# The experts' second inner half moves from VectorE to ScalarE

## Chip, core and metric

One core of one Trainium2 chip. The metric is the device time of one execution in microseconds, as the median of several runs. Lower is better.

## What is computed

Two decoder layers over 128 sequences of 64 tokens, 128 channels each. The last block, the one that the change touches, is a mixture of eight experts of which each token uses two:

```
logits = x_flat @ gate_W
gates = jax.nn.softmax(logits, axis=-1)
tk_g, tk_i = jax.lax.top_k(gates, TOP_K)
tk_g = tk_g / (jnp.sum(tk_g, axis=-1, keepdims=True) + 1e-08)
cw = jnp.sum(jax.nn.one_hot(tk_i, E, dtype=x.dtype) * tk_g[..., None], axis=1)
out = x_flat
for e in range(E):
    h = jax.nn.relu(x_flat @ W1[e] + b1[e])
    out = out + cw[:, e:e + 1] * (h @ W2[e] + b2[e])
```

`x_flat` is the block's input in rows of 128; `W1[e]` is 128 by 256, so `h` is 256 wide and is handled in two halves of 128. Ahead of it stand a Mamba-like block, a pointer attention, a quantized feed-forward block (its inner layer with Gelu is 512 wide), a double self-attention and a cross-attention.

## The kernel before

The 8192 tokens are cut into 16 groups of 512 (`groups`), each as four tiles of 128 tokens (`T`). Each group passes three chains: `chain_a` (Mamba block, pointer attention, quantized feed-forward), `chain_b` (self-attention) and `chain_c` (cross-attention, experts). Every engine runs its own program. In the steady part, step `i` works on chain A of group `i`, chain B of group `i-1` and chain C of group `i-2` at the same time; each chain is a Python generator that yields at labelled places, and a string of letters per engine (`ORDER`) says which chain takes its next piece on that engine. So the order on each engine is fixed by hand, the same in each of the 14 steady steps, and an engine that waits in one chain holds up the other two behind it. After the last step a drain runs chains B and C, and then chain C of the last group runs alone.

The experts are the last part of chain C. TensorE does `up(e)` for expert `e`: three fp16 matmuls of 512 columns (L1880, L1881, L1882) into bank 0 of the PSUM tensor `PC` for the first half of the inner layer, then three into bank 1 for the second, each half with a `w1_ps` of its own. One engine per half adds the bias, takes the ReLU and writes `hid` (named room_hidden in the profile): ScalarE the first (L1435, `hid_act`), VectorE the second (L1212, `hid_dve`). TensorE starts `up(e+1)` in a bank when the half of `e` in it is read, and multiplies `hid` by the second weights (L1908, 16 matmuls) when both halves and the accumulator are ready. VectorE then adds the product, weighted, to `acc` (L1225, four instructions).

Around it on the same engines, from the other chains: the quantized feed-forward of chain A (TensorE L1655 into `PA`, VectorE L1000, ScalarE's Gelu L1343 after a load of its table, VectorE's row maximum L1005, ScalarE's scaling L1347, VectorE L1011, TensorE's transposes L1663), and the attention of chain B (VectorE L1051, ScalarE's copy of the shift L1374, TensorE L1732 and L1742, ScalarE's exponentials L1378, TensorE L1775). Two of them wait for one another in both directions: TensorE's fourth L1655 goes into the bank that VectorE's second L1000 has read, and in chain A the step ends with VectorE's sum L1020, from which chain B and, over SyncE's loads, the next chain A go on.

Of the kernel before, what the change touches and what calls it, by code (L numbers as in the profile page):

```python
# [10 lines left out]
ALU = mybir.AluOpType  # L11
ACT = mybir.ActivationFunctionType
# [12 lines left out]
E = 8  # L25
# [70 lines left out]
def program(nc, a, out, groups=GROUPS):  # L96
    ctx = ExitStack()
    with ctx:
        def sb(name, shape, dt=fp32):
            return ctx.enter_context(nc.sbuf_tensor(name, shape, dt))  # L100

        def sem(name):
            return ctx.enter_context(nc.semaphore(name))
# [3 lines left out]
        PC = ctx.enter_context(nc.psum_tensor("PC", [P, 3, 512], fp32))  # L107
# [69 lines left out]
        mb1 = sb("mb1", [P, 2 * E])  # L177
# [55 lines left out]
        hid = part("hidden", 0, [2, 2, N])  # L233
# [110 lines left out]
        def sig(name):  # L344

            if name not in s:
                s[name] = sem(name)
            return s[name]

        def tile(t):  # L350
            return slice(t * P, t * P + P)
# [285 lines left out]
        def _(v):  # L637
# [450 lines left out]
            def chain_c(i):  # L1088
# [115 lines left out]
                for e in range(E + 1):  # L1204
                    yield f"X{e}"
                    if e == 0:
                        v.wait_ge(sig("xh_ready"), i * T + T)
                    if e < E:
                        v.wait_ge(sig("w1_ps"), i * 16 + 2 * e + 2)
                        if e >= 2:  # L1210
                            v.wait_ge(sig("w2_ps"), i * 8 + e - 1)
                        v.tensor_scalar(hid[:, e % 2, 1, :], PC[:, 1, :], mb1[:, 2 * e + 1:2 * e + 2], 0.0, ALU.add,  # L1212
                                        ALU.max).then_inc(sig("hid_dve"), 1)
                    if e < E:
                        yield f"X{e}"
                    if e == 0:
                        v.wait_ge(sig("b2_ps"), i + 1)
                        v.tensor_tensor(acc[:, :, :], acc[:, :, :], PC[:, 2, :].rearrange("p (t d) -> p t d", t=T),
                                        ALU.add).then_inc(sig("acc"), 1)
                    else:  # L1220
                        v.wait_ge(sig("w2_ps"), i * 8 + e)
                        for t in range(T):
                            if t == 0:
                                v.wait_ge(sig("acc"), i * 8 + e)
                            ins = v.scalar_tensor_tensor(acc[:, t, :], PC[:, 2, t * P:t * P + P], cwt[:, t, e - 1:e],  # L1225
                                                         acc[:, t, :], ALU.mult, ALU.add)
                            if e == E:
                                ins.then_inc(sig("out_ready"), 1)
                        if e < E:
                            ins.then_inc(sig("acc"), 1)  # L1230
# [7 lines left out]
            for i in range(2, groups):  # L1238
                interleave(ORDER["vector"], {"A": chain_a(i), "B": chain_b(i - 1), "C": chain_c(i - 2)})
            interleave(ORDER["drain_vector"], {"B": chain_b(groups - 1), "C": chain_c(groups - 2)})  # L1240
            alone(chain_c(groups - 1))


        @block.scalar
        def _(act):
# [143 lines left out]
            def chain_c(i):  # L1389
# [40 lines left out]
                for e in range(E):  # L1430
                    yield f"X{e}"
                    act.wait_ge(sig("w1_ps"), i * 16 + 2 * e + 1)
                    if e >= 2:
                        act.wait_ge(sig("w2_ps"), i * 8 + e - 1)
                    act.activation(hid[:, e % 2, 0, :], PC[:, 0, :], ACT.Relu, bias=mb1[:, 2 * e:2 * e + 1]).then_inc(sig("hid_act"), 1)  # L1435

            head = chain_a(0)
            until(head, "A11")
# [13 lines left out]
        def _(pe):  # L1452
# [326 lines left out]
            def chain_c(i):  # L1779
# [95 lines left out]
                def up(e):  # L1875
                    for c_ in range(2):
                        if e >= 1:
                            pe.wait_ge(sig(("hid_act", "hid_dve")[c_]), i * 8 + e)
                        hi, lo = mw1h[:, e, P * c_:P * c_ + P], mw1l[:, e, P * c_:P * c_ + P]
                        mm(PC[:, c_, :], hi, bhh[:, :], start=True, stop=False)  # L1880
                        mm(PC[:, c_, :], hi, bhl[:, :], start=False, stop=False)  # L1881
                        mm(PC[:, c_, :], lo, bhh[:, :], start=False, stop=True).then_inc(sig("w1_ps"), 1)  # L1882
# [14 lines left out]
                for e in range(E):  # L1897
                    yield f"X{e}"
                    if e + 1 < E:
                        up(e + 1)  # L1900
                    yield f"X{e}"

                    pe.wait_ge(sig("hid_act"), i * 8 + e + 1)
                    pe.wait_ge(sig("hid_dve"), i * 8 + e + 1)
                    pe.wait_ge(sig("acc"), i * 8 + e + 1)
                    for t in range(T):
                        for c_ in range(2):
                            ins = mm(PC[:, 2, tile(t)], hid[:, e % 2, c_, tile(t)], mw2[:, 2 * e + c_, :], start=(c_ == 0), stop=(c_ == 1))  # L1908
                    ins.then_inc(sig("w2_ps"), 1)
# [41 lines left out]
```

## Time and profile before

| | us |
|---|---|
| median of 3 runs | 2515.18 |
| lowest, highest | 2514.28, 2519.87 |
| the profiled execution | 2514.34 |
| its span in the trace | 2512.5 |
| TensorE busy | 2141.3 (85%) |
| VectorE busy | 1885.7 (75%) |
| ScalarE busy | 1150.1 (46%) |
| GpSimd busy | 459.8 (18%) |
| mean granted TensorE clock | 0.909 |

Times in the trace count from the start of the span. The device time of the profiled execution is 1.84 us more than its span. Busy shares are means over the whole span; which engine sets the time at a place is read from the chain of waits there, which follows the work that ended last back through whatever released it. The granted clock is TensorE's: 1.00 is 2.4 GHz and 0.50 is 1.2 GHz, and a value between the two is the mean of a stretch in which it was both.

### The profile page before, as it was taken

How to read it: one execution, taken by the hardware profiler on the slowest of the kernel's cores; microseconds unless marked ns; L12 is line 12 of the kernel's file. 1: busy time of each engine (PE TensorE's matmuls, PEld its weight loads, DVE VectorE, ACT ScalarE, POOL GpSimd, SP SyncE). 2: the span in 40 equal slices, each digit the busy share in tenths (PEclk: the TensorE clock that was granted, in tenths of full speed). 3: DMA queues.
4: the chain of work that ended last, by engine and by line, in shares of the span. 5: the costliest groups of instructions: out<-in, count | busy, mean ns of one | idle time of the engine just before them, and what ended most of it. 6: DMA issues, size and time to landing. Idle time of an engine off the chain costs nothing.

```text
span 2512.5 us, 71183 instructions
## 1 busy us (share of the span) xinstructions
PE 2141.3 (85%) x30394; PEld 1599.2 (64%) x30410; DVE 1885.7 (75%) x6077; ACT 1150.1 (46%) x2019; POOL 459.8 (18%) x948
## 2 busy tenths in 40 slices
PE   3467898989989898998989898998989899897867
PEld 2344676766667676766767676666767676675655
DVE  5455778787887888788787878788788878876444
ACT  2143545546454544545354554645454454544321
POOL 3121112111221212212211211122121211220000
PEclk7677799999999999999999999999999999998877
DMA  4000000000000000000000000000000000000000
GB/s 112 7 5 8 2 15 6 15 6 8 8 6 15 6 15 6 15 6 2 15 6 15 6 15 6 8 9 6 15 6 15 6 15 6 2 4 6 4 6 5
DMA packets 64045, 27.35 MB, mean 11 GB/s; under 512 B 32601, under 2 KB 62625, under 8 KB 63729
## 3 DMA queue, kind: packets, MB, share of 16 engines
q1 hardware_dynamic: 61568, 22.35, 3.5%
q8 instruction: 239, 3.92, 0.6%
q10 hardware_dynamic: 2160, 0.45, 0.1%
q14 instruction: 78, 0.63, 0.1%
HBM read 18.60 MB, written 4.19 MB: 9 GB/s over the span
## 4 chain that ended last, share of the span: by engine, by line
PE 57%; DVE 24%; ACT 10%; issue 6%; POOL 2%; SPq 1%; DMA 0%; another core or an unknown queue 0%; DVEq 0%; POOLq 0%
PE PC L1908 7%; PE PB L1775 4%; PE PA L1595 3%; DVE acc L1225 2%; PE PA L1581 2%; PE PA L1600 2%; DVE nmx L1051 2%; PE PB L1720 2%; PE PB L1742 2%; PE PC L1775 2%; PE PC L1848 2%; PE PB L1761 2%; PE PB L1711 2%; PE PC L1880 2%; PE PB L1732 2%
## 5 line engine op out<-in xcount | busy, mean ns | idle before, releaser
L1908 PE MATMUL PC<-mw,room_hidden 128*128 128x128 f32 x2048 | 259.4, 280 | 2.1 <-DVE acc L1225 2.0
L1908 PEld LDWEIGHTS PC<-mw,room_hidden 128*128 128x128 f32 x2048 | 241.5, 192 | 13.1 <-issue 5.0
L537 POOL TENSOR_TENSOR rs<-var,mhalf 128x8 f32<-128x8 f32 (+1 forms) x64 | 75.6, 1181 | 879.4 <-DVE var L775 366.6
L1051 DVE TENSOR_REDUCE nmx<-PB 128x16 f32<-128x1024 f32 x128 | 156.0, 1219 | 60.7 <-PE PB L1720 60.6
L1378 ACT ACTIVATE room_turn<-PB 128x512 f32<-128x512 f32 x256 | 138.9, 595 | 106.8 <-PE PB L1742 106.2
L1775 PE MATMUL PB<-Vx,room_turn 128*64 128x54 f32 x4096 | 162.2, 238 | 25.2 <-ACT room_turn L1378 25.2
L1225 DVE SCALAR_TENSOR_TENSOR acc<-PC,cwt,acc 128x128 f32<-128x128 f32 x512 | 143.8, 343 | 52.9 <-PE PC L1908 52.5
L1775 PEld LDWEIGHTS PB<-Vx,room_turn 128*64 128x64 f32 x4096 | 144.8, 151 | 52.9 <-ACT room_turn L1378 41.6
L1435 ACT ACTIVATE room_hidden<-PC,mb 128x512 f32<-128x512 f32 x128 | 87.6, 685 | 134.9 <-PE PC L1882 134.8
L1374 ACT ACTIVATE shift<-PB 16x256 bf16<-16x256 bf16 x128 | 47.9, 374 | 198.3 <-PE PB L1726 197.6
L1416 ACT ACTIVATE room_prob<-room_prob 128x512 f32<-128x512 f32 x128 | 77.7, 631 | 85.0 <-DVE room_prob L1133 85.0
L1720 PEld LDWEIGHTS PB<-room_keys 32*64 32x64 f16 x4096 | 67.2, 107 | 76.2 <-issue 57.1
L584 POOL TENSOR_TENSOR prod<-O,sc 128x192 f32<-128x192 f32 x128 | 60.8, 511 | 289.3 <-DVE sc L955 289.3
L1256 ACT ACTIVATE room_cturn<-PC 128x512 f32<-128x512 f32 x128 | 69.6, 594 | 89.7 <-PE PC L1848 87.8
L1212 DVE TENSOR_SCALAR room_hidden<-PC,mb 128x512 f32<-128x512 f32 x128 | 95.3, 744 | 9.5 <-PE PC L1882 9.2
L1880 PE MATMUL PC<-bhh,mw1h 128*128 128x512 f16 x256 | 102.2, 399 | 0.1
L1732 PE MATMUL PB<-shift,pick 80*128 80x256 bf16 x512 | 81.1, 283 | 24.7 <-ACT shift L1374 24.7
L1881 PE MATMUL PC<-bhl,mw1h 128*128 128x512 f16 x256 | 101.1, 395 | 0.0
L1882 PE MATMUL PC<-bhh,mw1l 128*128 128x512 f16 x256 | 100.8, 394 | 0.0
L1124 DVE TENSOR_TENSOR room_prob<-PC,maskE 128x512 f32<-128x512 f32 x128 | 87.4, 683 | 17.5 <-PE PC L1837 17.5
L1742 PE MATMUL PB<-room_keys 32*64 32x64 f16 x4096 | 96.6, 199 | 4.7
L1720 PE MATMUL PB<-room_keys 32*64 32x64 f16 x4096 | 96.0, 198 | 4.7
(365 smaller groups left out, 5289.6 us busy)
## 6 DMA issues: line engine op xcount, KB each, us to landing
xin<-in_x_dram SPq DMA_DIRECT2D x16, 256.0 KB, 3.0
ctxn<-in_ctx_dram SPq DMA_DIRECT2D x16, 256.0 KB, 3.1
out_dram<-acc SPq DMA_DIRECT2D x16, 256.0 KB, 2.3
idsb<-in_itok_BxS_dram SPq DMA_DIRECT2D x32, 64.0 KB, 2.6
maskE<-in_mask_Bx1xSxS_ff_dram SPq DMA_DIRECT2D x16, 128.0 KB, 2.3
room_cturn<-in_L_ffn_W_dram SPq DMA_DIRECT2D x1, 1024.0 KB
room_hidden<-in_L_ffn_W_dram SPq DMA_DIRECT2D x2, 256.0 KB
w_in<-in_L_attn_W_in_dram ACTq DMA_DIRECT2D x1, 274.0 KB, 3.3
```

The source lines that it names most:

```text
L1051: v.tensor_reduce(nmx[:, t % 2, :], PB[:, :, :].rearrange("p k (a s) -> p (k a) s", s=S), AX.X, ALU.max, negate=True).then_inc(sig("shift_ ...
L1212: v.tensor_scalar(hid[:, e % 2, 1, :], PC[:, 1, :], mb1[:, 2 * e + 1:2 * e + 2], 0.0, ALU.add, ALU.max).then_inc(sig("hid_dve"), 1)
L1225: ins = v.scalar_tensor_tensor(acc[:, t, :], PC[:, 2, t * P:t * P + P], cwt[:, t, e - 1:e], acc[:, t, :], ALU.mult, ALU.add)
L1378: act.activation(PT[:, t % 2, q, :, :].rearrange("p a s -> p (a s)"), PB[:, q, :], ACT.Exp).then_inc(sig("PT_ready"), 1)
L1720: ins = mm(PB[S * b:S * b + S, j % 2, at:at + S], augT[rows_, t, 0, c_, S * b:S * b + S], augT[rows_, t, 1, c_, S * b:S * b + S], start=Fa ...
L1732: mm(PB[:, j % 2, at:at + 256], pick[:, j, :], shift[:, t % 2, :], start=(j < 2), stop=False, skip_group_check=True)
L1742: ins = mm(PB[S * h2:S * h2 + S, j % 2, at:at + S], augT[rows_, t, 1, 2 * cc + h2, S * b:S * b + S], augT[rows_, t, 0, 2 * cc + h2, S * b: ...
L1775: ins = mm(dst[S * b:S * b + S, VW * a_:VW * a_ + 3 * VW], src[:, t % 2, j % 2, 2 * (j // 2) + cc, S * b:S * b + S], vals[:, at:at + 3 * V ...
L1880: mm(PC[:, c_, :], hi, bhh[:, :], start=True, stop=False)
L1881: mm(PC[:, c_, :], hi, bhl[:, :], start=False, stop=False)
L1882: mm(PC[:, c_, :], lo, bhh[:, :], start=False, stop=True).then_inc(sig("w1_ps"), 1)
L1908: ins = mm(PC[:, 2, tile(t)], hid[:, e % 2, c_, tile(t)], mw2[:, 2 * e + c_, :], start=(c_ == 0), stop=(c_ == 1))
```

## The change

ScalarE takes both halves of the inner layer, the second directly behind the first, and VectorE none. The two semaphores get new names, since both are now ScalarE's. All the other instructions and the letters of `ORDER` stay as they are.

```diff
                     if e < E:
-                        v.wait_ge(sig("w1_ps"), i * 16 + 2 * e + 2)
-                        if e >= 2:
-                            v.wait_ge(sig("w2_ps"), i * 8 + e - 1)
-                        v.tensor_scalar(hid[:, e % 2, 1, :], PC[:, 1, :], mb1[:, 2 * e + 1:2 * e + 2], 0.0, ALU.add,
-                                        ALU.max).then_inc(sig("hid_dve"), 1)
-                    if e < E:
                         yield f"X{e}"
...
                     act.wait_ge(sig("w1_ps"), i * 16 + 2 * e + 1)
                     if e >= 2:
                         act.wait_ge(sig("w2_ps"), i * 8 + e - 1)
-                    act.activation(hid[:, e % 2, 0, :], PC[:, 0, :], ACT.Relu, bias=mb1[:, 2 * e:2 * e + 1]).then_inc(sig("hid_act"), 1)
+                    act.activation(hid[:, e % 2, 0, :], PC[:, 0, :], ACT.Relu, bias=mb1[:, 2 * e:2 * e + 1]).then_inc(sig("hid_one"), 1)
+                    act.wait_ge(sig("w1_ps"), i * 16 + 2 * e + 2)
+                    act.activation(hid[:, e % 2, 1, :], PC[:, 1, :], ACT.Relu,
+                                   bias=mb1[:, 2 * e + 1:2 * e + 2]).then_inc(sig("hid_two"), 1)
...
                         if e >= 1:
-                            pe.wait_ge(sig(("hid_act", "hid_dve")[c_]), i * 8 + e)
+                            pe.wait_ge(sig(("hid_one", "hid_two")[c_]), i * 8 + e)
...
-                    pe.wait_ge(sig("hid_act"), i * 8 + e + 1)
-                    pe.wait_ge(sig("hid_dve"), i * 8 + e + 1)
+                    pe.wait_ge(sig("hid_one"), i * 8 + e + 1)
+                    pe.wait_ge(sig("hid_two"), i * 8 + e + 1)
```

VectorE's order around the feed-forward's inner layer (L1000) in a steady step, before:

```order
L996 TENSOR_SCALAR xq<-t 128x512
L1212 TENSOR_SCALAR room_hidden<-PC,mb 128x512
L1225 SCALAR_TENSOR_TENSOR acc<-PC,cwt,acc 128x128 x4
L1051 TENSOR_REDUCE nmx<-PB 128x16
L1057 CAST shs<-nmx 128x2x8
L1059 TENSOR_TENSOR shs<-nmx,shs 128x2x8
L1212 TENSOR_SCALAR room_hidden<-PC,mb 128x512
L1000 SCALAR_TENSOR_TENSOR room_seg<-PA,asc,fb 128x512 x4
L1225 SCALAR_TENSOR_TENSOR acc<-PC,cwt,acc 128x128 x4
L1005 TENSOR_REDUCE amx<-room_seg 128x1 x2
L1212 TENSOR_SCALAR room_hidden<-PC,mb 128x512
L1005 TENSOR_REDUCE amx<-room_seg 128x1 x2
```

The same place with the change (L1219 there is L1225 of before):

```order
L996 TENSOR_SCALAR xq<-t 128x512
L1219 SCALAR_TENSOR_TENSOR acc<-PC,cwt,acc 128x128 x4
L1051 TENSOR_REDUCE nmx<-PB 128x16
L1057 CAST shs<-nmx 128x2x8
L1059 TENSOR_TENSOR shs<-nmx,shs 128x2x8
L1000 SCALAR_TENSOR_TENSOR room_seg<-PA,asc,fb 128x512 x4
L1219 SCALAR_TENSOR_TENSOR acc<-PC,cwt,acc 128x128 x4
L1005 TENSOR_REDUCE amx<-room_seg 128x1 x4
```

Three of the eight L1212 of a step stood here, for the experts 5, 6 and 7; they are gone and nothing else moved.

ScalarE's order from the ReLU of expert 6 to the scaling of the feed-forward, before:

```order
L1435 ACTIVATE room_hidden<-PC,mb 128x512
L1343 ACT_TABLE_LOAD
L1343 ACTIVATE room_seg<-room_seg 128x512 x2
L1435 ACTIVATE room_hidden<-PC,mb 128x512
L1374 ACTIVATE shift<-PB 16x256
L1343 ACTIVATE room_seg<-room_seg 128x512 x2
L1378 ACT_TABLE_LOAD
L1378 ACTIVATE room_turn<-PB 128x512 x2
L1347 ACTIVATE room_seg<-room_seg,ainv 128x512 x4
```

The same place with the change (L1429 and L1431 are the two ReLUs; L1337, L1368, L1372 and L1341 are L1343, L1374, L1378 and L1347 of before):

```order
L1429 ACTIVATE room_hidden<-PC,mb 128x512
L1431 ACTIVATE room_hidden<-PC,mb 128x512
L1337 ACT_TABLE_LOAD
L1337 ACTIVATE room_seg<-room_seg 128x512 x2
L1429 ACTIVATE room_hidden<-PC,mb 128x512
L1431 ACTIVATE room_hidden<-PC,mb 128x512
L1368 ACTIVATE shift<-PB 16x256
L1337 ACTIVATE room_seg<-room_seg 128x512 x2
L1372 ACT_TABLE_LOAD
L1372 ACTIVATE room_turn<-PB 128x512 x2
L1341 ACTIVATE room_seg<-room_seg,ainv 128x512 x4
```

Each ReLU has a second one behind it, ahead of the table load for Gelu and ahead of the copy of the shift; no table load was added.

## Rows read from the trace of the kernel before

**Rows 1.** The page, part 4: the chain that ended last, by engine.

```profile
PE 57%; DVE 24%; ACT 10%; issue 6%; POOL 2%; SPq 1%; DMA 0%; another core or an unknown queue 0%; DVEq 0%; POOLq 0%
```

**Rows 2.** Groups: line, engine, tiles, count | busy us, mean ns | idle before, releaser.

```profile
L1435 ACT ACTIVATE room_hidden<-PC,mb 128x512 f32<-128x512 f32 x128 | 87.6, 685 | 134.9 <-PE PC L1882 134.8
...
L1212 DVE TENSOR_SCALAR room_hidden<-PC,mb 128x512 f32<-128x512 f32 x128 | 95.3, 744 | 9.5 <-PE PC L1882 9.2
```

**Rows 3.** The chain of waits, 1112 to 1122: start us, us, what.

```profile
1112.20 0.74 DVE room_hidden L1212
...
1121.04 0.66 DVE room_hidden L1212
```

**Rows 4.** Timeline of VectorE: start us, us, what, idle before.

```profile
1116.10 2.72 DVE L1000 SCALAR_TENSOR_TENSOR room_seg<-PA,asc,fb 128x512 f32<-128x512 f32 x4
...
1123.53 1.13 DVE L1225 SCALAR_TENSOR_TENSOR acc<-PC,cwt,acc 128x128 f32<-128x128 f32 x4
```

**Rows 5.** Timeline of ScalarE, experts 4 and 7.

```profile
1101.86 0.69 ACT L1435 ACTIVATE room_hidden<-PC,mb 128x512 f32<-128x512 f32 x1 [0.16 <-PE PC L1882]
1102.57 0.37 ACT L1374 ACTIVATE shift<-PB 16x256 bf16<-16x256 bf16 x1
...
1118.75 0.69 ACT L1435 ACTIVATE room_hidden<-PC,mb 128x512 f32<-128x512 f32 x1 [0.58 <-PE PC L1882]
1119.46 0.37 ACT L1374 ACTIVATE shift<-PB 16x256 bf16<-16x256 bf16 x1
...
1122.32 1.09 ACT L1378 ACTIVATE room_turn<-PB 128x512 f32<-128x512 f32 x2
```

**Rows 6.** Timeline of TensorE, the same stretch.

```profile
1103.42 0.61 PE L1732 MATMUL PB<-shift,pick 80*128 80x256 bf16 x4
...
1116.09 0.38 PE L1655 MATMUL PA<-f1T,xqT 128*128 128x512 bf16 x1
1117.56 0.39 PE L1655 MATMUL PA<-f1T,xqT 128*128 128x512 bf16 x1 [1.10 <-DVE room_seg L1000]
...
1119.89 0.61 PE L1732 MATMUL PB<-shift,pick 80*128 80x256 bf16 x4 [0.53 <-ACT shift L1374]
...
1121.13 2.05 PE L1908 MATMUL PC<-mw,room_hidden 128*128 128x128 f32 x16
...
1125.05 0.40 PE L1663 MATMUL PA<-identb,room_chan 128*128 128x128 bf16 x4 [0.44 <-DVE room_chan L1011]
```

**Rows 7.** Timeline of VectorE: the first L1212 of a step, in four steps.

```profile
369.21 0.74 DVE L1212 TENSOR_SCALAR room_hidden<-PC,mb 128x512 f32<-128x512 f32 x1
...
511.85 0.74 DVE L1212 TENSOR_SCALAR room_hidden<-PC,mb 128x512 f32<-128x512 f32 x1
...
1371.83 0.74 DVE L1212 TENSOR_SCALAR room_hidden<-PC,mb 128x512 f32<-128x512 f32 x1
...
2088.64 0.74 DVE L1212 TENSOR_SCALAR room_hidden<-PC,mb 128x512 f32<-128x512 f32 x1
```

**Rows 8.** Stretches: us, busy of PE, PEld, DVE, ACT, POOL, then PEclk, DMA share, GB/s.

```profile
418.36:419.36 1.00, 0.90 (x4) 0.54 (x4) 1.00 (x6) 0.00 (x0) 0.64 (x1) 0.86 0.00 0
561.72:562.72 1.00, 1.00 (x5) 0.56 (x5) 1.00 (x5) 0.48 (x1) 0.00 (x0) 0.86 0.00 0
...
1708.60:1709.60 1.00, 1.00 (x5) 0.57 (x5) 1.00 (x5) 0.60 (x1) 0.00 (x0) 0.86 0.00 0
```

**Rows 9.** Timeline of TensorE: L1581 and L1585 in the first step and a later one.

```profile
456.59 3.77 PE L1581 MATMUL PA<-ones,room_gate 128*128 128x128 f32 x16 [0.76 <-ACT room_gate L1310]
460.20 1.95 PE L1585 MATMUL PA<-w_out,room_chan 128*128 128x128 f32 x16
...
1029.36 3.95 PE L1581 MATMUL PA<-ones,room_gate 128*128 128x128 f32 x16 [0.96 <-ACT room_gate L1310]
1033.11 2.13 PE L1585 MATMUL PA<-w_out,room_chan 128*128 128x128 f32 x16
```

**Rows 10.** The last group alone: VectorE's half of expert 7.

```profile
2503.26 0.75 DVE L1212 TENSOR_SCALAR room_hidden<-PC,mb 128x512 f32<-128x512 f32 x1 [0.17 <-PE PC L1882]
```

## The prediction

> **What bounds the kernel now.** First the chain of waits by engine: TensorE holds 57% of it and VectorE 24%, ScalarE 10% [rows 1]. So TensorE sets most of a step, and the question is whether the moved work lies in one of VectorE's parts of the chain. The groups give its size: 128 ReLUs on each engine, 685 ns on ScalarE and 744 on VectorE [rows 2]. Followed through one steady step (there are 14, and they repeat), the chain is TensorE's up to the fourth expert and VectorE's from about 1107 to 1124.6; three of the eight L1212 lie on it, for the experts 5, 6 and 7, of which the first and the last are shown [rows 3]. Then I read that stretch engine by engine [rows 4 to 6], and last how the steps follow one another in time, beside the granted clock [rows 7, 8], because a gain inside a step is worth 14 times its size only if nothing gives it back between steps.
>
> **The change, part by part.**
>
> *VectorE loses eight L1212 per step.* Back to back one takes 0.66 of VectorE's time in the chain [rows 3]. The five for the experts 0 to 4 lie beside work of TensorE, which is what the chain shows there: nothing gained. The three others are followed below.
>
> *ScalarE gets eight more.* The half has to be ready for TensorE no later than now. Where ScalarE is free, it is: the first half's ReLU starts, takes 0.69, and the second half's matmuls are by then done, so it ends 1.38 after the first start; VectorE, which had to wait for the second half's matmuls, ended at about the same time. What is late next is what stands behind the ReLU on ScalarE, at two places.
>
> *Place one, expert 4.* The ReLU starts at 1101.86 and the copy of the shift at 1102.57 [rows 5]; TensorE's L1732 takes that shift at 1103.42 [rows 6], having no wait before it. With the second ReLU the copy runs from 1103.26 to 1103.63, and L1732, which starts 0.06 after such a copy (1119.46 + 0.37 against 1119.89), starts at 1103.69. TensorE is on the chain here, so this costs 0.27, of which 0.2 remains after the overlap of the matmuls ahead. I take 0.2; everything behind is 0.2 later.
>
> *Place two, experts 5 to 7.* Two L1212 fewer ahead of L1000: its first piece starts at 1116.10 − 2 × 0.66 + 0.20 = 1114.98, and its second piece ends about 1.33 later, at 1116.31. For that piece TensorE's fourth L1655 idled 1.10 and started at 1117.56; the third started at 1116.09, right behind L1908 [rows 6]. Now the fourth is bound by TensorE itself: 1116.09 + 0.20 + 0.22 = 1116.51, so 1.05 earlier. `up(7)` follows, and ScalarE's first ReLU of expert 7 moves from 1118.75 to 1117.70. The second one takes 0.69 of that back: the shift starts at 1119.10 instead of 1119.46 [rows 5], L1732 at 1119.54 instead of 1119.89, L1908 of expert 6 at 1120.79 instead of 1121.13, and the exponentials end at 1123.06 instead of 1123.41. VectorE's L1225 for it started at 1123.53, late by its own queue [rows 4]; now it waits for L1908, which ends some 2.1 after its start: 1122.88. L1011 and TensorE's L1663 behind it come 0.65 earlier, 1124.40 instead of 1125.05 [rows 6], and the rest of the step with them.
>
> *The sum inside a step* is therefore −0.65. Its bounds: no more than the three L1212 can be gained, 3 × 0.66 = 2.0; no more can be lost than both ScalarE delays with no gain at all, 0.20 + 0.69 = 0.89. I take −0.65, since each link of it has a row. Over 14 steps that would be −9.1, with ends of −28 and +12.5.
>
> *ReLU on this engine.* ScalarE's ReLU is the shorter of the two, 685 against 744 ns [rows 2]. The Trainium skill (page "ScalarE: Activation LUTs", section "Rules for kernel authors") says the opposite of the change: relu belongs on VectorE and not on ScalarE. On duration this trace doesn't bear it out; by the rule the moved work costs more than it frees, which is the slower rival below.
>
> *The fill, the drain and the last group.* In the last group alone, VectorE's half of expert 7 is ready long before L1908 needs it (it starts at 2503.26 [rows 10] and TensorE is busy with expert 6 until 2505.3); ScalarE does nothing else there. The drain holds one more set of experts, in which ScalarE is mostly idle. I count both at 0, covered by TensorE; without that cover it would be 0.69 for some of the 16 ReLUs.
>
> *What the steps do with a gain.* This is the term that decides. The first L1212 of a step comes at 369.21 and, one step on, at 511.85: 142.64. Later it comes at 1371.83 and, five steps on, at 2088.64: 143.36 a step [rows 7]. The same instructions in the same order take 0.72 more. The granted clock says why: there are stretches in each step where it is 0.50, and one begins inside each of the three stretches of rows 8, which I cut one times and eight times 143.36 apart. All three show 0.86 [rows 8]: so the low stretches stood 143.36 apart already when the steps were 142.64. The steps came earlier and earlier against them and stopped gaining when they kept the same pace. One place where the price is seen is L1581, which starts inside a low stretch, behind ScalarE: from its start to the end of L1585 it is 460.20 + 1.95 − 456.59 = 5.56 in the first step and 1033.11 + 2.13 − 1029.36 = 5.88 later [rows 9]. An earlier start puts more matmuls at 1.2 GHz. In all, the steps slid by 0.72 in the first step and by 0.18 in the six after it (511.85 + 6 × 143.36 = 1372.01, against 1371.83), and lost 0.72 by these 0.9: 0.8 per microsecond. From the two levels alone, 1 us more of bound work at 1.2 instead of 2.4 GHz costs 0.5; those are my two ends.
>
> So a step shortened by 0.65 slides 0.65 / 0.8 = 0.8 earlier (1.3 with 0.5) and is then 143.36 again. What is left is that slide, once, and the 0.65 of the last step, less than 2 us in all: 2514.34 − 0.8 − 0.65 = 2512.9. The Trainium skill (page "TensorE: Matmul & The Clock Gate", Part 1) says that the monitor's window is "free-running" and doesn't reset when the kernel starts; the equal 0.86 of rows 8 agree.
>
> The profiled execution, 2514.34, lies 0.84 below the median of the runs; runs begin anywhere against the clock's own pace, and I forecast 2513.5 between the two bases. What a measurement of this kernel can tell from no change is about 0.2%, 5.0 us.
>
> **The rivals.** *A: the gain is kept.* The low stretches follow the work after all, or the slide moves the work out of one of them. For it: nothing in the rows shows how far the pace holds, only that it holds over 0.9 us of slide; a larger slide may let a low stretch fall on an idle TensorE. Against it: five steps in the middle that average 143.36 to 0.01 [rows 7]. Time: 2514.34 − 9.1 = 2505.2; if a low stretch dropped out too, less. Chance 0.2.
>
> *B: ScalarE becomes the bound, slower than before.* The second ReLU of expert 7 stands ahead of the shift, two Gelus, a table load and two exponentials; if L1908 or a late table load holds L1655 so that the 1.05 doesn't come, the 0.69 lies open, and with 0.2 from expert 4 a step is 0.89 longer: 14 × 0.89 = 12.5, 2526.8. It decides from the point where the first ReLU of expert 7 comes less than 0.69 earlier. Against it: idle of 1.10 before L1655, and a slide to a later place gives up to 0.72 back in the same way as it takes it. Chance 0.1.
>
> *C: the change doesn't do what it says*, for example by a further table load: the order shows none, so I give it nothing of its own.
>
> **How the numbers follow.** The forecast, steps that keep 143.36, has 0.7; its own range is 2511 to 2517. A 0.2, B 0.1. The range of 8 in 10 takes in most of A: 2504 to 2519, its upper end from the highest run before, 2519.87, and a small part of B. By over 0.2% faster is A, under 2509.3: 0.2. Slower is B, over 2519.4: 0.1. The rest, 0.7, is within.
>
> **What would show it.** VectorE's busy time falls by 95 us and ScalarE's rises by about 88. L1000 starts over 1 us earlier in its step against TensorE's L1655, whose wait of 1.10 is gone; L1732 after expert 7 comes about 0.35 earlier, L1663 about 0.65. Between the middle steps the same instruction comes at 143.36 as before, but at another place against the stretches of low clock, and L1581 with L1585 takes longer than 5.88. It is wrong if steps in the middle are 142.7 apart (A), or over 143.36, with ScalarE's shift or Gelu ahead of TensorE in the chain (B).

## The result: 2487.54 us, 1.1% faster than before

| | before | changed |
|---|---|---|
| median of 3 runs, us | 2515.18 | 2487.54 |
| lowest, highest | 2514.28, 2519.87 | 2486.73, 2493.11 |
| the profiled execution, its span | 2514.34, 2512.5 | 2486.73, 2484.9 |
| mean granted clock | 0.909 | 0.911 |

The ratio is 0.9892, with a 95% interval of 0.987 to 0.9915. The forecast of 2513.5 and its range of 2504 to 2519 are both above it. The two spans differ by 27.6 us, and the sections below account for these 27.6.

### The profile page after: what moved, and what is told of

Same layout as the page of the kernel before. It is cut to its first block, busy times and chain, and to the rows that moved or that the text cites. A ratio compares the mean times of both kernels' runs of the same rounds, so it can differ in the third digit from the quotient of the medians.

```text
span 2484.9 us, 71087 instructions
## 1 busy us (share of the span) xinstructions
PE 2121.0 (85%) x30394; PEld 1595.0 (64%) x30410; DVE 1799.2 (72%) x5949; ACT 1228.8 (49%) x2147; POOL 460.0 (19%) x948
## 4 chain that ended last, share of the span: by engine, by line
PE 42%; DVE 21%; issue 20%; ACT 10%; POOL 5%; SPq 1%; DMA 0%; another core or an unknown queue 0%; DVEq 0%; POOLq 0%
PE PC L1905 9%; PE PB L1772 3%; PE PC L1877 2%; POOL rs L537 2%; PE PB L1739 2%; PE PC L1879 2%; PE PC L1878 2%; DVE nmx L1051 2%; DVE bh L1099 2%; PE PB L1717 2%; PE PB L1729 2%; DVE acc L1219 1%; PE PA L1578 1%; DVE mx L1127 1%; PE PB L1708 1%
## 5 line engine op out<-in xcount | busy, mean ns | idle before, releaser
L1905 PE MATMUL PC<-mw,room_hidden 128*128 128x128 f32 x2048 | 267.2, 285 | 2.1 <-DVE acc L1219 2.0
L1905 PEld LDWEIGHTS PC<-mw,room_hidden 128*128 128x128 f32 x2048 | 248.7, 197 | 13.0 <-issue 5.0
L1219 DVE SCALAR_TENSOR_TENSOR acc<-PC,cwt,acc 128x128 f32<-128x128 f32 x512 | 143.8, 344 | 108.3 <-PE PC L1905 108.3
L1372 ACT ACTIVATE room_turn<-PB 128x512 f32<-128x512 f32 x256 | 138.9, 594 | 93.4 <-PE PB L1739 92.9
L1429 ACT ACTIVATE room_hidden<-PC,mb 128x512 f32<-128x512 f32 x128 | 87.7, 685 | 107.8 <-PE PC L1879 107.8
L1368 ACT ACTIVATE shift<-PB 16x256 bf16<-16x256 bf16 x128 | 48.0, 375 | 173.1 <-PE PB L1723 172.4
L537 POOL TENSOR_TENSOR brs<-bvar,mhalf 128x4 f32<-128x4 f32 x32 | 32.4, 1013 | 360.6 <-DVE bvar L1095 360.6
```

What stands on the lines that cost most here:

```text
L537: pool.tensor_tensor(dst, src, mhalf[:, 0:k], ALU.pow).then_inc(sig(done), 1)
L1372: act.activation(PT[:, t % 2, q, :, :].rearrange("p a s -> p (a s)"), PB[:, q, :], ACT.Exp).then_inc(sig("PT_ready"), 1)
```

## The profile after

The page first: busy time by engine, then the chain that ended last.

```profile
PE 2121.0 (85%) x30394; PEld 1595.0 (64%) x30410; DVE 1799.2 (72%) x5949; ACT 1228.8 (49%) x2147; POOL 460.0 (19%) x948
...
PE 42%; DVE 21%; issue 20%; ACT 10%; POOL 5%; SPq 1%; DMA 0%; another core or an unknown queue 0%; DVEq 0%; POOLq 0%
```

VectorE lost 86.5 us of busy time and ScalarE gained 78.7, where 95 and about 88 had been forecast. Against the rows of the groups before [rows 2] that is 0.68 and 0.61 per ReLU, less than 744 and 685 ns, because neighbours on an engine overlap by some 0.07. TensorE's busy time fell by 20.3 us although not one of its instructions was removed: the same matmuls took less time. That is the first sign of where the gain is from. The shares of the two chains can't be set side by side, since in each step the changed kernel's chain runs for 20.45 us through idle time of GpSimd for which the profile shows no cause ("issue").

**Inside one step.** The middle of a step, in the timelines of the changed kernel: VectorE around L1000, then ScalarE's ReLUs of the experts 4 and 7 with the copy of the shift behind them, then TensorE. They answer to rows 4, 5 and 6.

```profile
1106.40 1.40 DVE L1000 SCALAR_TENSOR_TENSOR room_seg<-PA,asc,fb 128x512 f32<-128x512 f32 x2
1108.12 1.41 DVE L1000 SCALAR_TENSOR_TENSOR room_seg<-PA,asc,fb 128x512 f32<-128x512 f32 x2 [0.32 <-PE PA L1652]
...
1114.22 1.13 DVE L1219 SCALAR_TENSOR_TENSOR acc<-PC,cwt,acc 128x128 f32<-128x128 f32 x4 [0.55 <-PE PC L1905]
```

```profile
1093.26 0.69 ACT L1429 ACTIVATE room_hidden<-PC,mb 128x512 f32<-128x512 f32 x1 [0.16 <-PE PC L1879]
1093.90 0.69 ACT L1431 ACTIVATE room_hidden<-PC,mb 128x512 f32<-128x512 f32 x1
1094.62 0.38 ACT L1368 ACTIVATE shift<-PB 16x256 bf16<-16x256 bf16 x1
...
1109.09 0.69 ACT L1429 ACTIVATE room_hidden<-PC,mb 128x512 f32<-128x512 f32 x1 [0.26 <-PE PC L1879]
1109.74 0.69 ACT L1431 ACTIVATE room_hidden<-PC,mb 128x512 f32<-128x512 f32 x1
1110.45 0.38 ACT L1368 ACTIVATE shift<-PB 16x256 bf16<-16x256 bf16 x1
```

```profile
1095.05 0.61 PE L1729 MATMUL PB<-shift,pick 80*128 80x256 bf16 x4 [0.16 <-ACT shift L1368]
...
1107.70 0.59 PE L1652 MATMUL PA<-f1T,xqT 128*128 128x512 bf16 x2
...
1110.88 0.61 PE L1729 MATMUL PB<-shift,pick 80*128 80x256 bf16 x4 [1.18 <-ACT shift L1368]
...
1115.73 0.40 PE L1660 MATMUL PA<-identb,room_chan 128*128 128x128 bf16 x4
```

To compare them, each time is taken from the start of its step, a point 0.23 ahead of the first transpose of `cwt` on TensorE (L1890, after L1887), in every kernel alike: 1082.31 before, 1073.75 after.

| | before | after | moved | predicted |
|---|---|---|---|---|
| L1732 for expert 4 | 21.11 | 21.30 | +0.19 | +0.2 |
| first L1000 | 33.79 | 32.65 | −1.14 | −1.12 |
| first ReLU of expert 7 | 36.44 | 35.34 | −1.10 | −1.05 |
| L1732 behind expert 7 | 37.58 | 37.13 | −0.45 | −0.35 |
| L1663 | 42.74 | 41.98 | −0.76 | −0.65 |

The fourth L1655 no longer waits for L1000: the third and the fourth now stand in one row of two, where there was a wait of 1.10 [rows 6]. So far the steps of the prediction are there.

**Between steps.** Now stretches, each one step long, of before and of the changed kernel (length, then busy time and instructions of PE, PEld, DVE, ACT and POOL, then PEclk).

```profile
366.41:509.04 142.63, 128.95 (x1902) 97.37 (x1901) 116.14 (x376) 71.61 (x127) 28.15 (x58) 0.95 0.04 9
1082.31:1225.66 143.35, 129.65 (x1902) 97.57 (x1901) 115.92 (x376) 71.60 (x127) 28.14 (x58) 0.95 0.04 9
```

```profile
507.13:648.85 141.72, 128.32 (x1902) 97.55 (x1901) 110.75 (x368) 76.47 (x135) 28.16 (x58) 0.95 0.04 9
648.85:790.46 141.61, 128.71 (x1902) 97.65 (x1901) 110.51 (x368) 76.58 (x135) 28.17 (x58) 0.95 0.04 9
...
1073.75:1215.46 141.71, 128.33 (x1902) 97.55 (x1901) 110.74 (x368) 76.47 (x135) 28.18 (x58) 0.95 0.04 9
1215.46:1357.06 141.60, 128.70 (x1902) 97.67 (x1901) 110.51 (x368) 76.56 (x135) 28.17 (x58) 0.95 0.04 9
```

Steps no longer repeat singly but in pairs, 141.71 and 141.60, with a mean of 141.66. That is 1.70 less than 143.36, where the in-step gain is 0.76. TensorE's timeline at the gate's matmuls (L1872, after L1869), late in the step, shows the place where the step gets shorter. Before:

```profile
1217.78 2.07 PE L1872 MATMUL PC<-gate,bhT 128*128 128x128 f32 x8 [0.69 <-ACT bhT L1256]
...
1219.86 0.63 PE L1880 MATMUL PC<-bhh,mw1h 128*128 128x512 f16 x1
...
1221.83 0.60 PE L1732 MATMUL PB<-shift,pick 80*128 80x256 bf16 x4
```

And after:

```profile
1208.93 1.16 PE L1869 MATMUL PC<-gate,bhT 128*128 128x128 f32 x8 [0.69 <-ACT bhT L1250]
...
1210.32 0.39 PE L1877 MATMUL PC<-bhh,mw1h 128*128 128x512 f16 x1
...
1211.62 0.60 PE L1729 MATMUL PB<-shift,pick 80*128 80x256 bf16 x4
```

The granted clock of these stretches, before and then after in both steps of a pair:

```profile
1217.60:1220.90 3.30, 3.12 (x13) 2.47 (x14) 2.36 (x17) 1.39 (x4) 0.87 (x3) 0.53 0.00 0
```

```profile
1208.90:1212.20 3.30, 3.15 (x24) 2.02 (x26) 3.08 (x26) 1.67 (x4) 0.73 (x2) 1.00 0.00 0
1350.40:1353.70 3.30, 3.05 (x20) 1.98 (x20) 3.08 (x25) 1.77 (x5) 0.83 (x3) 1.00 0.00 0
```

The same eight matmuls and those behind them took 1221.83 − 1217.78 = 4.05 at a clock of 0.53 and take 1211.62 − 1208.93 = 2.69 at 1.00: 1.36 less, in both steps of a pair. The idle of 0.69 ahead of them is unchanged. Up to L1872 only 0.29 of the 0.76 was left (135.47 from the step's start before, 135.18 after); in the other step of a pair L1869 starts at 1350.53 − 1215.46 = 135.07, 0.40 earlier. So a step is 0.3 to 0.4 shorter up to the gate, and 1.36 at the gate: 1.7.

The low clock at the gate did not drop out of the step, though: it lies elsewhere. These are all the stretches at 0.50 in one step of before, and then in the two steps of a pair:

```profile
1135.88:1139.29 3.41, 3.41 (x13) 2.79 (x13) 2.72 (x12) 1.29 (x4) 0.00 (x0) 0.50 0.00 0
1170.01:1176.84 6.83, 5.87 (x50) 5.59 (x51) 6.50 (x14) 2.43 (x4) 0.00 (x0) 0.50 0.01 2
1217.80:1221.21 3.41, 3.41 (x14) 2.52 (x15) 2.47 (x20) 1.39 (x3) 0.67 (x2) 0.50 0.01 2
```

```profile
1124.76:1128.17 3.41, 3.11 (x13) 2.60 (x14) 3.41 (x13) 1.19 (x2) 0.84 (x1) 0.50 0.00 0
1158.89:1169.13 10.24, 9.16 (x92) 8.69 (x93) 9.39 (x19) 4.32 (x8) 1.40 (x1) 0.50 0.01 2
1254.46:1257.87 3.41, 3.41 (x29) 3.19 (x30) 1.57 (x8) 3.40 (x7) 0.00 (x0) 0.50 0.00 0
1268.12:1271.53 3.41, 3.41 (x15) 2.87 (x15) 3.20 (x12) 1.19 (x2) 0.38 (x1) 0.50 0.00 0
1302.25:1309.08 6.83, 5.98 (x78) 5.51 (x79) 6.73 (x14) 2.86 (x5) 0.00 (x0) 0.50 0.01 2
```

A step of before has 13.65 us at the low clock, and so has each step of a pair. None lies at the gate any more. Instead, the second stretch of the one step is longer (10.24 for 6.83), and the other step has one more, ahead of L1660. There it costs less than the 1.36 of the gate. In the first step L1581 and L1585 together (L1578 and L1582 after) take 6.92 (1162.83 to 1169.75), more than the 5.88 of before, as the prediction said; in the second they take 5.41 (1305.95 to 1311.36), but L1660 starts at 1258.63, which is 43.17 into its step: 0.43 later than before, not 0.76 earlier. So a step gains 0.76 by the work and, net, some 0.9 by where the same amount of low clock lies.

The 27.6 us of the profiled executions come in three parts. The first step starts at 365.51 instead of 366.41: 0.9. The 13 steps from there take 2206.98 − 365.51 = 1841.47 instead of 2229.23 − 366.41 = 1862.82: 21.35. The rest, the last steady step with the drain, is 5.35 shorter, at a higher mean clock. Before, then after:

```profile
2229.23:2512.50 283.27, 217.26 (x2759) 164.41 (x2756) 159.03 (x476) 85.11 (x155) 18.51 (x34) 0.81 0.02 5
```

```profile
2206.98:2484.90 277.92, 213.10 (x2759) 160.56 (x2756) 142.19 (x452) 99.86 (x179) 18.51 (x34) 0.83 0.02 5
```

## The experiments

The theory after the result: the change shortens a step by 0.75 of work, and what the total makes of it is decided by where the stretches of low clock come to lie, over several steps. The rival: the time follows the work, and the step of 143.36 before held something else that the second ReLU on VectorE caused. In the expectations these are theory 1 and theory 2. The medians and ratios are set beside those of the kernel before on the same chip, 2514.62 (22 runs), 2514.65 (15 runs) and 2514.76 (23 runs) in the three groups of experiments. The changed kernel itself was timed only for the result above (2487.54, 3 runs, with 2515.18 for the kernel before), and differences from it are taken from there. Steps are cut as above.

**The gate's low stretch taken away alone.** The kernel before, with three matmuls of 512 columns into a free bank ahead of L1872, in the place where TensorE idled.

```diff
                 norm_T(0, 1)
                 yield "E02"
+                for _ in range(3):
+                    mm(PC[:, 1, :], mw1h[:, 0, 0:P], mw1h[:, 1:3, :].rearrange("p e f -> p (e f)"), start=True, stop=True)
```

> The kernel before, with three more matmuls of 512 columns per step, in the 0.69 us in which TensorE idles ahead of the gate's matmuls L1872; their product is overwritten unread, and VectorE keeps its half. Theory 1 (the lost low-clock stretch): the gate and the first up-matmuls then run at 2.4 GHz as in the changed kernel, each middle step is about 1.4 us shorter than 143.36, and the whole is 2491 to 2503. Theory 2 (the time came from VectorE's queue inside the step): nothing was taken from VectorE, so 2515 or, with the added work, up to 0.6 us a step more, 2515 to 2524.

Measured 2515.5 (2513.53 to 2520.08, 11 runs), ratio 1.0003, 0.9994 to 1.0012. Two steps:

```profile
1082.68:1228.10 145.42, 131.79 (x1906) 98.14 (x1904) 115.68 (x376) 71.66 (x127) 28.18 (x58) 0.93 0.04 9
1228.10:1369.39 141.29, 128.20 (x1906) 96.40 (x1904) 116.11 (x376) 71.66 (x127) 28.18 (x58) 0.96 0.04 9
```

Theory 1's forecast, 2491 to 2503, was missed, and the time is the one that theory 2 gave. The steps tell more: the low stretch at the gate is gone, but they now alternate with a mean of 143.36, and every second one has more low clock elsewhere (a mean clock of 0.93, where a step of before has 0.95). So the gate is where the changed kernel's gain shows, but it isn't a gain that can be had by itself, and this run alone doesn't tell the two theories apart.

**Work added to the kernel before.** One VectorE add of 512 columns ahead of L1020, on chain A's critical part, in each step, some 0.6 us.

```diff
                 v.wait_ge(sig("f2_ps"), i + 1)
+                v.tensor_tensor(spare[:, 0:512], fb1[:, 0:512], fb1[:, 0:512], ALU.add)
                 for t in range(T):
```

> The kernel before, with one VectorE addition of 512 columns (about 0.6 us) into an unused buffer ahead of L1020, in each of the 16 passes of chain A, where VectorE is on the chain. Theory 1 (steps keep the clock's pace): the steps slide later against the low stretches, win back what they had lost, stay at 143.36, and the whole is within 2 us of before, 2514 to 2517. Theory 2 (a delay on the chain counts in every step): 14 to 16 times 0.6, 2523 to 2525.

Measured 2505.14 (2504.23 to 2505.81, 6 runs), ratio 0.9966, 0.9953 to 0.9978: faster with more to do.

```profile
1508.70:1652.06 143.36, 129.16 (x1903) 97.48 (x1901) 116.68 (x377) 71.65 (x127) 28.18 (x58) 0.95 0.04 9
```

Both theories missed the time, and the steps are as theory 1 has them: they take the 0.6 up completely. The 13 steps are 1862.68 long, as before. The gain is outside of them: the first step starts 3.6 earlier, and the rest, from 2225.51 to the end of the span of 2502.4, takes 276.9 instead of 283.27. So a last part shorter by as much as the changed kernel's 5.35 comes about without the change, too.

**The second ReLU left out.** The changed kernel without its second ReLU: `hid`'s second half is left out of the computation and its matmuls read the first half again. TensorE's waits for that half, not shown here, are left out with it.

```diff
-                    act.wait_ge(sig("w1_ps"), i * 16 + 2 * e + 2)
-                    act.activation(hid[:, e % 2, 1, :], PC[:, 1, :], ACT.Relu,
-                                   bias=mb1[:, 2 * e + 1:2 * e + 2]).then_inc(sig("hid_two"), 1)
...
-                            ins = mm(PC[:, 2, tile(t)], hid[:, e % 2, c_, tile(t)], mw2[:, 2 * e + c_, :], start=(c_ == 0), stop=(c_ == 1))
+                            ins = mm(PC[:, 2, tile(t)], hid[:, e % 2, 0, tile(t)], mw2[:, 2 * e + c_, :], start=(c_ == 0), stop=(c_ == 1))
```

> The changed kernel without the second ReLU: neither engine does the second half, and the second weights take the first half twice, so the inner layer's second half is left out of the result. It shows what VectorE's freed time is worth alone. Both theories: expert 4 costs nothing, and inside a step L1663 comes about 1.5 us earlier than in the kernel before, 0.7 more than in the changed one. Theory 1: the whole depends on where the low stretches fall, 2470 to 2490, and the middle steps are again a round number of the clock's pace apart, one by one or in pairs. Theory 2: 2487.5 minus 14 times 0.7, 2477 to 2478.

Measured 2497.69 (2496.4 to 2500.05, 5 runs), ratio 0.9933, 0.992 to 0.9947: 10 us slower than the changed kernel, which does more.

```profile
1078.15:1219.12 140.97, 128.43 (x1903) 97.67 (x1901) 110.69 (x368) 71.62 (x127) 28.19 (x58) 0.95 0.04 9
1219.12:1362.87 143.75, 130.92 (x1903) 98.05 (x1901) 110.31 (x368) 71.59 (x127) 28.18 (x58) 0.93 0.04 9
1362.87:1504.82 141.95, 129.50 (x1903) 97.81 (x1901) 110.35 (x368) 71.61 (x127) 28.18 (x58) 0.94 0.04 9
```

L1663 comes 1.6 earlier in such a step than before. The steps go in threes with a mean of 142.22. Both forecasts of the time were missed (2470 to 2490, and 2477 to 2478). The rival, by which time follows work, can't give this: less work on ScalarE, none added anywhere, and a longer step.

**VectorE's queue kept full.** The changed kernel with a vain VectorE add in each place where L1212 stood.

```diff
                     if e < E:
+                        if not (first(i) and e == 0):
+                            v.wait_ge(sig("vain"), i * 8 + e)
+                        v.tensor_tensor(spare[:, :], fb1[:, :], fb1[:, :], ALU.add).then_inc(sig("vain"), 1)
                         yield f"X{e}"
```

> The changed kernel, with a VectorE addition of 512 columns into an unused buffer at each place from which its half was taken: ScalarE has the second ReLU, but VectorE gets no time back. Inside a step L1732 after expert 7 comes about 0.8 later than before and L1663 0.5 to 0.7 later. Theory 1: such a loss is taken up by the slide, the steps are 143.36 and the whole is 2513 to 2518, as before. Theory 2: 14 times 0.6 more than before, 2523 to 2525.

Measured 2514.61 (2510.85 to 2519.99, 11 runs), ratio 1.0, 0.999 to 1.0009.

```profile
1081.93:1226.31 144.38, 130.19 (x1903) 99.10 (x1901) 115.31 (x376) 76.65 (x135) 28.71 (x58) 0.94 0.04 9
1226.31:1367.95 141.64, 127.45 (x1903) 96.18 (x1901) 115.55 (x376) 76.52 (x135) 28.52 (x58) 0.96 0.04 9
1367.95:1512.01 144.06, 129.74 (x1903) 97.77 (x1901) 115.34 (x376) 76.53 (x135) 28.54 (x58) 0.94 0.04 9
```

ScalarE's additions with no relief of VectorE: L1663 is 0.48 later in two of the three steps (in the third a low stretch lies ahead of it), and the mean of three is 143.36. So the relief of VectorE's queue is what makes the in-step gain; and again a step 0.48 longer in its middle costs nothing in the total, where theory 2 had 2523 to 2525.

**The clock kept high in both kernels.** Fillers like those of the first experiment in six places of a step where TensorE idles, 24 matmuls a step, in the kernel before and in the changed one.

```diff
                 yield "A02"
+                if not first(i) and i > 1:
+                    fill(PA[:, 1, :], 8)
                 norm_T(2, 0)
...
                 yield "A12"
+                if i > 1:
+                    fill(PA[:, 2, :], 4)
...
+            def fill(bank, n):
+                for _ in range(n):
+                    mm(bank, mw1h[:, 0, 0:P], mw1h[:, 1:3, :].rearrange("p e f -> p (e f)"), start=True, stop=True)
```

The other four places have 3 each.

> The kernel before, with up to 24 more matmuls of 512 columns per step in six places where TensorE idles or does little (ahead of L1514 at the head of chain A 8, of L1581 4, of the gate L1872 3, of L1787 3, of the masked scores 3, of their weighting 3); their products are overwritten unread. Theory 1: no stretch of a middle step is at 1.2 GHz any more, the steps leave 143.36, all alike from the first on, at 139 to 142, the whole 2450 to 2495. Theory 2 (the clock is no matter): the added matmuls, 5 us a step, gain nothing, 2515 or more.

> The changed kernel with the same added matmuls. With the clock at 2.4 GHz in both, what is left is the gain inside a step. Theory 1: 0.75 per step as the two traces show it between the gate and L1663, so 10 to 11 us less than the kernel before with the same matmuls. Theory 2: all 27 us are VectorE's, 25 to 29 us less than it.

Measured 2475.23 (2474.48 to 2476.24, 5 runs), ratio 0.9844, 0.9831 to 0.9858, on the kernel before, and 2472.66 (2466.47 to 2476.07, 5 runs), ratio 0.9831, 0.9817 to 0.9844, on the changed one. A clean step of each, before and then changed:

```profile
1490.25:1630.41 140.16, 129.62 (x1927) 94.59 (x1925) 115.82 (x376) 71.62 (x127) 28.15 (x58) 1.00 0.04 10
```

```profile
1065.98:1205.42 139.44, 129.49 (x1927) 94.75 (x1925) 110.41 (x368) 76.43 (x135) 28.14 (x58) 1.00 0.04 10
1205.42:1346.00 140.58, 130.82 (x1927) 95.69 (x1925) 110.61 (x368) 76.53 (x135) 28.15 (x58) 0.99 0.04 10
```

With a clock of 1.00 throughout, the change is worth 0.72 to 0.75 a step (other clean steps have 140.17 and 139.42), which is the in-step gain and nothing else. This is the run that decides between the theories: with the low stretches out of the way, nothing is left of the other 0.9 a step. The same 13.65 us of low clock cost 143.36 − 140.17 = 3.19 a step in the kernel before and 141.66 − 139.42 = 2.24 in the changed one, or a little more, as the fillers cost something themselves. The two medians are only 2.6 apart, not the 10 to 11 that theory 1 gave (theory 2 had 25 to 29): some steps still catch a low stretch and are longer for it (140.58, at 0.99), four of the 13 in the kernel before and eight in the changed one. The profiled executions, 2474.77 and 2467.79, are 7.0 apart.

**Part of the change.** Only the second halves of the experts 5 and 6 go to ScalarE, so that ScalarE has no more than before ahead of the shifts of the experts 4 and 7.

```diff
-                    if e < E:
+                    if e < E and e not in MOVED:
...
+                    if e in MOVED:
+                        act.wait_ge(sig("w1_ps"), i * 16 + 2 * e + 2)
+                        act.activation(hid[:, e % 2, 1, :], PC[:, 1, :], ACT.Relu,
+                                       bias=mb1[:, 2 * e + 1:2 * e + 2]).then_inc(sig("hid_two"), 1)
```

> Only the second halves of the experts 5 and 6 go to ScalarE, the other six stay on VectorE: the two L1212 ahead of L1000 are gone, and neither the shift after expert 4 nor that after expert 7 has a second ReLU ahead of it. Inside a step L1732 after expert 7 and L1663 come 1.2 to 1.3 earlier than in the kernel before (0.45 and 0.75 in the changed one). If that is all that counts (theory 2), 14 times 0.5 less than the changed kernel, about 2480. Theory 1: the whole goes by where the low stretches fall, 2475 to 2505, and may lie above the changed kernel in spite of the shorter way inside a step.

Measured 2514.23 (2510.45 to 2519.91, 11 runs), ratio 1.0, 0.9991 to 1.0009.

```profile
1082.81:1227.32 144.51, 130.99 (x1903) 98.01 (x1901) 114.53 (x374) 72.83 (x129) 28.18 (x58) 0.93 0.04 9
1227.32:1369.55 142.23, 129.33 (x1903) 97.49 (x1901) 114.87 (x374) 72.83 (x129) 28.18 (x58) 0.95 0.04 9
```

Inside a step it is better than the whole change: L1732 is 1.28 earlier and L1663 0.91 (1.2 to 1.3 was expected for both). In the total it is worth nothing: 143.37 as the mean of two. Both forecasts of its time were too low, 2475 to 2505 and 2480. It is the time that I had forecast for the whole change; so that forecast wasn't wrong in kind, though these steps alternate where I had each at 143.36.

**Small delays.** The add of the second experiment in the changed kernel, at 512, 64 and 256 columns (the sum behind it starts 0.61, 0.14 and 0.34 us later for it), and at 256 in the kernel before.

> The changed kernel with the VectorE addition of 512 columns (about 0.6 us) ahead of L1020 in each step. Inside a step 0.15 is left of the gain. Theory 1: the pairs of steps of 283.3 break up and the time is not 0.6 times the steps more: either near 2488 still (taken up) or near 2505 to 2515 (the steps of 143.36 again). Theory 2: 2487.5 plus 14 to 16 times 0.6, 2496 to 2497.

> The changed kernel with a VectorE add of 64 columns (about 0.13 us) ahead of chain A's last sum, once in each step. If time followed the work, 14 x 0.13: 1.8 us more, 2489. If the steps settle between the low-clock stretches, the in-step delay is taken up by the pattern: either the mean of two steps stays 283.3 and the time is within 5 us of 2487.5, or the pattern breaks as with the delay of 0.6 and the time is 10 us or more off.

> The same with 256 columns (about 0.33 us). By the work alone 14 x 0.33: 4.6 us more, 2492. With the delay of 0.6 it was 69 us more. If the steps settle on a few patterns, the mean step is one that was seen already (141.66, 143.36 or 146.77) and not one in between: 2487, about 2512 or about 2556. A mean step of about 142.0, with every step alike, would be against it.

> The kernel before with the add of 256 columns ahead of the same sum. By the work alone 4.6 us more, 2519. With 0.6 more per step it kept steps of 143.36 and was 9.5 us faster by fill and drain. If the steps settle, they are 143.36 again and only fill and drain differ: between 2503 and 2520, and no step mean of 143.7.

| | median, us (lowest to highest) | ratio, interval | over the kernel that it changes | mean step |
|---|---|---|---|---|
| changed, 64 columns | 2509.05 (2506.74 to 2514.28) | 0.998, 0.9971 to 0.9989 | +21.5 | 143.36, of three |
| changed, 256 columns | 2522.98 (2517.84 to 2530.46) | 1.0035, 1.0023 to 1.0047 | +35.4 | 144.50, of six |
| changed, 512 columns | 2556.1 (2554.2 to 2561.28) | 1.0164, 1.015 to 1.0178 | +68.6 | 146.77, each |
| before, 256 columns | 2515.29 (2510.23 to 2516.32) | 1.0, 0.9991 to 1.0009 | +0.5 | 143.36, each from the seventh on |

Three steps with 64 columns, and one with 512:

```profile
1226.29:1367.96 141.67, 128.67 (x1902) 97.64 (x1901) 110.65 (x369) 76.52 (x135) 28.14 (x58) 0.95 0.04 9
1367.96:1513.15 145.19, 131.23 (x1902) 98.11 (x1901) 110.28 (x369) 76.42 (x135) 28.14 (x58) 0.93 0.04 9
1513.15:1656.38 143.23, 129.95 (x1902) 99.13 (x1901) 110.73 (x369) 76.53 (x135) 28.13 (x58) 0.94 0.04 9
```

```profile
1106.36:1253.13 146.77, 132.58 (x1903) 99.49 (x1901) 110.63 (x369) 76.56 (x135) 28.18 (x58) 0.92 0.04 9
```

A seventh of a microsecond a step, 2 us in all, costs the changed kernel 21.5, and 0.6 a step, 8.4 in all, costs 68.6. The kernel before takes the same 0.6 and is 9.5 faster. Here the amount of low clock changes as well: the mean clock of the step of 146.77 is 0.92, where the changed kernel's steps have 0.95. With 64 columns the first step of the pattern is the changed kernel's (141.67), and the second, which starts in another place against the low stretches, is 145.19 instead of 141.71. Of the expectations, two were off. For 512 columns theory 1 gave 2488 or 2505 to 2515, and theory 2 gave 2496 to 2497; it came out over 40 us above either. For 256 columns in the changed kernel I had named the means seen so far, and it settled on six steps (from 1231.72 to 2098.72: 867.0) with a mean that none had had. The other two came out as expected.

**More fillers in the changed kernel.** The same six places, with 12 matmuls instead of 8 at the first and 4 instead of 3 at another, and 2 more in a seventh, behind the matmuls of `y_ps`: 31 a step. Its expectation compares it with the changed kernel's run with 24.

> The changed kernel with the idle places of TensorE filled as in the run of that name without the second word, and with more in them: 12 instead of 8 matmuls at the first place, 4 instead of 3 at the fifth, and two behind the matmuls ahead of A12. If the time above the clean steps of 139.42 is nothing but low-clock stretches, the clean steps become more of the 13 and the time falls below 2472.66, down to about 2465; a clean step stays within 0.3 of 139.42. If the fillers begin to stand in the way of real work, a clean step is longer than 139.7 and the time is the same or over it.

Measured 2463.55 (2462.6 to 2468.5, 5 runs), ratio 0.98, 0.9787 to 0.9813, the fastest of all. A clean step and one with a low stretch:

```profile
1066.66:1206.26 139.60, 130.81 (x1933) 95.42 (x1932) 110.45 (x368) 76.48 (x135) 28.20 (x58) 1.00 0.04 10
1345.88:1486.88 141.00, 132.24 (x1933) 96.23 (x1932) 110.64 (x368) 76.58 (x135) 28.19 (x58) 0.99 0.04 9
```

Ten of the 13 steps are clean, at 139.6, where it was five; every fourth still catches one low stretch and costs 1.4. The added fillers cost 0.2 a step of their own (139.6 against 139.42).

## Why the prediction was wrong

**Right: the engine and the place.** Expert 4 costs 0.19 for the 0.2 that I had, and the gain inside a step comes at L1000, by the L1212 on the chain; with VectorE's queue kept full there is none. The wait of 1.10 is gone, and L1000, the ReLU of expert 7, L1732 and L1663 moved as in the table above.

**A little off in size: the sum inside a step.** −0.65 was forecast and −0.76 measured, and 0.72 to 0.75 with the clock held at 1.00. The term was the second ReLU of expert 7: I took 0.69 off, but the pair takes 1110.45 − 1109.09 = 1.36 where one took 0.71 [rows 5], so 0.65, and the first ReLU came 1.10 earlier instead of 1.05.

**Right in kind: low stretches take a small change up.** The kernel before with 0.34 or 0.61 more per step, the part change with 0.91 less, and the changed kernel with vain adds all have a mean step of 143.36 or 143.37. I had seen single steps settle; they also settle in pairs and in threes.

**The step that failed** is "so a step shortened by 0.65 slides 0.65 / 0.8 = 0.8 earlier and is then 143.36 again". It took the slope of 0.8 from 0.9 us of slide in the kernel before and carried it over to another slide, where nothing says that the same instructions stand at the edges of the low stretches. What happened in its place: the steps settled in pairs with a mean of 141.66. Each still has 13.65 us of low clock, but none at the gate's matmuls (−1.36), and what lies ahead of the gate instead leaves 0.3 to 0.4 of the in-step gain up to there. Over 13 steps that is 21.35. Beside it stand 6.25 in the fill and the last part, for which I had the 0.65 of the last step and otherwise 0.

A neighbour of this case was in the text: rival A said that the slide might move the work out of a low stretch, and that the time would then be less than 2505.2. It had no price and no room in the range. A price could have been had from rows: L1872 and the matmuls behind it lay in a low stretch in each step. In it L1880 and L1881 start 0.42 apart (1219.86 and 1220.28 on TensorE's timeline), out of it 0.22, so nearly half of the 3.3 us of that stretch is the clock's price: some 1.4 a step, since 0.2 of it is idle, 19.6 over 14 steps, and with the 9.1 of the in-step gain 2514.34 − 28.7 = 2485.6. That this lies near the 2486.73 of the profiled execution is in part luck: a step gained 1.70 and not 1.4 + 0.65, since the low clock moved and did not go, and the last part made up for it. The other side needed the same: in the run with 0.6 more the low clock grew, and the time was over 2550. What the runs bore out is a range of one or two microseconds a step either way for where the low stretches come to lie, and more where they grow; mine said that the size of the edit bounds the size of the effect.

**Rival B** had its mechanism refuted: the shift stands behind two ReLUs and TensorE idles 1.18 for it (0.53 before), and it is still 0.45 earlier than before.

**Two rules beside the rows.** ScalarE's second ReLU takes 686 ns against VectorE's 744 for the same tile, and moving it off VectorE made a step at the full clock 0.72 to 0.75 shorter; the Trainium skill (page "ScalarE: Activation LUTs", section "Rules for kernel authors") puts relu on VectorE, with VectorE's speed in bf16 as the reason. In this kernel, with fp32 read from PSUM and VectorE on the chain, the measurement decides against the rule. The second is on the clock. The Trainium skill (page "TensorE: Matmul & The Clock Gate", section "Loop structure matters more than you think") says that whether matmuls stay warm is determined by the loop nest. The 139.4 against 141.7 with the idle places filled, at a clock of 1.00 against 0.95, agrees. The 64-column add leaves the loop nest and the order of TensorE as they are, costs 21.5 us, and brings steps with a clock of 0.93; so here a seventh of a microsecond on VectorE has a say in it as well.

**What stays open.** Why some stretches with an idle place ahead are granted 0.50 and others 1.00 was not measured by itself, so which pattern a given step length falls into can't be told ahead from these runs. The expectations show it: theory 1 had the kind of behaviour right, but of the twelve forecasts of a time that were made by it, seven were missed. Why the moved low clock costs less at its new places was not tested by itself either. How the 6.25 us in the fill and the last part come about was not followed piece by piece; that they move by as much without this change is shown by the second experiment (3.6 and 6.4).

## What to carry to other kernels

Where a periodic kernel has stretches of low clock in each step, price an edit twice: by the work that it moves, and by what the low stretches cost if they come to lie on other matmuls in each step (here 1.36 at a single place), and let the range hold both. Before a change of this size is judged, time it together with neighbours that add a small part of a microsecond; what of a gain falls away with +0.14 belongs to the place where the steps came to lie, not to the change. And look at filling the idle places of TensorE first: here it gave 39 us on the kernel before (24 matmuls a step) and 24 on the changed one (31 a step), and it made the change readable, since the clean steps then differed by what the change does inside a step.

## What the chip did that I had not expected

Seven kernels, that of before among them, settle at a mean step of 143.36 or 143.37, with L1663, where no low stretch lies ahead of it, from 0.91 earlier to 0.48 later in the step, in steps that repeat singly, in pairs or in threes. Adding 0.6 us of VectorE work to each step of the kernel before made it 9.5 us faster; leaving 16 × 8 ReLUs out of the changed one made it 10 slower. Two kernels with the same 13.65 us of low clock in a step paid 3.19 and 2.24 for it. And 31 matmuls a step whose results nobody reads took the changed kernel from 2487.54 to 2463.55.
